# A vision tower on one core: the causal mask of the key scores moves from a TensorE matmul to three GpSimd selections an image

**Profile.** The page is one execution under the profiler, slowest core; times in us unless marked ns, Lnnn a source line. Parts: engine busy times, 40 slices in busy tenths (PEclk is TensorE's granted clock), DMA queues, the critical chain, the costliest instruction groups (busy, mean ns, idle before and its releaser), DMA issues. The chain is left out here.

```text
span 3663.0 us, 73550 instructions
## 1 busy us (share of the span) xinstructions
PE 2995.6 (82%) x27030; PEld 2620.4 (72%) x27030; DVE 1906.8 (52%) x4983; ACT 1329.6 (36%) x2996; POOL 962.1 (26%) x1645
## 2 busy tenths in 40 slices
PE   4688888878887886849999748887888888859999
PEld 3576676766676765749999726666766666659999
DVE  3555565555565654743333246555565665544443
ACT  1333333333333332123333214444444444423333
POOL 3322232322322223740000133333333333100000
PEclk8899999998999996559999859998999999979999
DMA  3555555665555634321121145555555555311111
GB/s 106 93 102 111 102 106 99 105 111 99 98 108 101 109 66 145 112 80 56 58 60 53 53 76 100 102 103 101 101 103 103 107 107 104 69 54 53 45 52 39
DMA packets 378801, 325.18 MB, mean 89 GB/s; under 512 B 51203, under 2 KB 360867, under 8 KB 378499
## 3 DMA queue, kind: packets, MB, share of 16 engines
q1 hardware_dynamic: 369026, 301.78, 40.8%
q0 software_dynamic: 9472, 19.38, 1.9%
HBM read 131.36 MB, written 71.66 MB: 55 GB/s over the span
## 5 line engine op out<-in xcount | busy, mean ns | idle before, releaser
L633 DVE TENSOR_REDUCE a_mx<-a_ps_b 128x2 f32<-128x394 f32 (+1 forms) x1024 | 573.1, 566 | 520.4 <-PE a_ps_b L719 516.7
L445 ACT ACTIVATE a_probs<-a_ps_c 128x394 f32<-128x394 f32 (+1 forms) x1024 | 515.2, 504 | 798.6 <-PE a_ps_c L719 795.4
L714 PE MATMUL a_ps_c<-a_QT,a_KT 99*128 99x197 bf16 (+1 forms) x3072 | 374.0, 232 | 151.3 <-DMA a_QT<-a_mT 150.9
L759 PE MATMUL a_ps_work<-a_xs,a_wqk 128*96 128x394 f32 x1280 | 343.2, 406 | 156.5 <-DVE a_xs L598 95.0
L714 PE MATMUL a_ps_b<-a_KT,a_QT 96*128 96x197 bf16 (+1 forms) x3072 | 370.5, 231 | 24.5 <-DMA a_KT<-a_parts 19.3
L759 PEld LDWEIGHTS a_ps_work<-a_xs,a_wqk 128*96 128x96 f32 x1280 | 222.5, 189 | 226.5 <-DVE a_xs L598 110.5
L714 PEld LDWEIGHTS a_ps_c<-a_QT,a_KT 99*128 99x128 bf16 (+1 forms) x3072 | 209.4, 109 | 242.7 <-DMA a_QT<-a_mT 167.3
L387 POOL TENSOR_TENSOR a_parts<-a_rest,a_parts 96x788 bf16<-96x788 f32 x128 | 205.7, 1607 | 441.1 <-ACT a_parts L469 441.1
L719 PE MATMUL a_ps_b<-a_mask_q,a_ident_b 128*128 128x256 bf16 (+1 forms) x1024 | 311.4, 304 | 0.0
L719 PE MATMUL a_ps_c<-a_mask_k,a_ident_b 128*128 128x256 bf16 (+1 forms) x1024 | 311.0, 304 | 0.0
L714 PEld LDWEIGHTS a_ps_b<-a_KT,a_QT 96*128 96x128 bf16 (+1 forms) x3072 | 250.2, 110 | 65.8 <-DMA a_KT<-a_parts 20.2
(11 more groups left out here) (182 smaller groups left out, 5396.7 us busy)
## 6 DMA issues: line engine op xcount, KB each, us to landing
a_QT<-a_parts SPq DMA_DIRECT2D x768, 73.9 KB
a_KT<-a_parts SPq DMA_DIRECT2D x768, 73.9 KB
a_patches<-in_patches SPq DMA_DIRECT2D x99, 480.0 KB, 8.6
h_attn<-a_y SPq DMA_DIRECT2D x128, 96.0 KB
e_x<-sorted_x SPq DMA_DIRECT2D x37, 288.0 KB, 2.7
sorted_y<-e_y SPq DMA_DIRECT2D x37, 288.0 KB
f_h<-h_attn SPq DMA_DIRECT2D x33, 288.0 KB, 3.0
h_embed<-a_h SPq DMA_DIRECT2D x98, 96.0 KB, 7.1
```

Source lines behind the costliest of these rows:

```text
L445: nc.scalar.activation(dst[:, heads[0]:heads[0] + n], ps_c[k % 2][0:size, 0:n * width].rearrange("p (h q) -> p h q", h=n), ACT.Exp, scale= ...
L633: nc.vector.tensor_reduce(mx[0:size, g, t, heads[0]:heads[0] + n], ps_b[k % 2][0:size, 0:n * width].rearrange("p (h q) -> p h q", h=n), AX ...
L714: mm(bank[0:l1 - l0, n * width:(n + 1) * width], left[0:depth, hd, at + l0:at + l1], right[0:depth, hd, at + r0:at + r1], start=(n == 0), ...
L759: last = mm(ps_work[0:KC, 0:G], wqk[:, ws, c * KC:(c + 1) * KC].bitcast(F32R), xs[:, x, at:at + G].bitcast(F32R), start=(n == 0), stop=(n ...
```

**Starting point.**

- median of 3 runs: 3668.33 us (3664.29 to 3669.64)
- profiled execution: 3664.86 us, span 3663.0 us
- TensorE busy (matmuls / weight loads): 2995.6 / 2620.4 us (82% / 72%)
- VectorE, ScalarE, GpSimd busy: 1906.8, 1329.6, 962.1 us
- first attention, 500 to 700 us: TensorE, GpSimd, granted clock: 163.56, 58.77 us, 0.92
- second attention, 2500 to 2700 us: the same: 165.78, 69.86 us, 0.94
- key-score mask matmuls: 1024, 311.0 us busy, 304 ns each
- TensorE's wait for the maxima's transfer (a_QT<-a_mT), 300 to 1300 us: 83.5 us in 22 waits
- the same, 2250 to 3150 us: 15.6 us in 9 waits
- TensorE's wait for the maxima's split on GpSimd, 2250 to 3150 us: 28.7 us in 26 waits

**Task.**

```python
scores = jnp.einsum('bthd,bshd->bhts', Qh, Kh) / jnp.sqrt(jnp.float32(HEAD_DIM))
mask = jnp.triu(jnp.ones((t, t), bool), k=1)
scores = jnp.where(mask[None, None], -jnp.inf, scores)
attn = jax.nn.softmax(scores, axis=-1)
out = jnp.einsum('bhts,bshd->bthd', attn, Vh).reshape(b, t, d)
...
# second attention
score = jnp.einsum('bhqd,bhkd->bhqk', q, k) / jnp.float32(np.sqrt(dh))
causal = jnp.triu(jnp.ones((S, S), dtype=bool), k=1)
score = score + jnp.where(causal, jnp.float32(NEG), jnp.float32(0.0))
attn = jax.nn.softmax(score, axis=-1)
out = jnp.einsum('bhqk,bhkd->bhqd', attn, v)
```

**Modification.** The mask matmul of the key scores goes. The exponentials of entries that will be masked are computed and stored, and `affine_select` on GpSimd then writes zero over them, in place: heads 0 to 5 of the square corner of `probs0` (6 x 128 elements a partition), heads 6 to 11, and `probs1` (12 x 69). The weighing of an image's values waits for the three selections of that image in place of the last exponential. The row scores keep their mask. The calls of GpSimd's program are interleaved with the selections, and `gather_ahead` has moved against `rotated`.

```diff
--- before.py
+++ after.py
@@ -135,7 +135,6 @@
         ident = sb("ident", [P, P])
         ident_b = sb("ident_b", [P, P], BF16)
         mask_q = sb("mask_q", [P, P], BF16)
-        mask_k = sb("mask_k", [P, P], BF16)
         wqk = sb("wqk", [P, 4, 2 * D])
         wv = sb("wv", [P, 4, D])
         w_in = sb("w_in", [P, 2, 3 * D])
@@ -197,15 +196,16 @@
         v_ps, v_done = sem("v_ps"), sem("v_done")
         sq_ps, max_done, nm_step, nm_done = sem("sq_ps"), sem("max_done"), sem("nm_step"), sem("nm_done")
         mt_ps, mt_done, mrows_in = sem("mt_ps"), sem("mt_done"), sems("mrows_in", 2)
-        sk_ps, exp_done, av_ps, o_done, ot_ps = sem("sk_ps"), sem("exp_done"), sem("av_ps"), sem("o_done"), sem("ot_ps")
+        sk_ps, exp_done, causal, av_ps, o_done, ot_ps = sem("sk_ps"), sem("exp_done"), sem("causal"), sem("av_ps"), sem("o_done"), sem("ot_ps")
         inv_done, on_done, ont_ps, ont_done = sem("inv_done"), sem("on_done"), sem("ont_ps"), sem("ont_done")
         y_ps, hres_in, y_done, y_out = sem("y_ps"), sems("hres_in", 2), sem("y_done"), sems("y_out", 2)
 
         NS = 8
         NK = 2 * NS
-        CONSTS = 14
+        CONSTS = 12
         LN_STEPS = 3
         NM_STEPS = 4
+        SELECTS = 3
         HI, MID, LO = range(3)
         Q_SLOTS = (HI, MID, HI, MID, LO, HI)
         K_SLOTS = (HI, HI, MID, MID, HI, LO)
@@ -340,15 +340,13 @@
 
         @block.gpsimd
         def _(pool):
-            setup = [lambda: nc.gpsimd.memset(mask_q[:], 0.0), lambda: nc.gpsimd.memset(mask_k[:], 0.0),
+            setup = [lambda: nc.gpsimd.memset(mask_q[:], 0.0),
                      lambda: nc.gpsimd.memset(mx[:], 0.0), lambda: nc.gpsimd.memset(neg_half[:], -0.5)]
             setup += [lambda t=t: nc.gpsimd.memset(t[:], 0.0) for t in h_res]
             setup += [lambda t=t: nc.gpsimd.memset(t[:], 1.0) for t in V]
             setup += [lambda t=t: nc.gpsimd.memset(t[SK:P], 1.0) for t in KT]
             setup += [lambda: nc.gpsimd.affine_select(out=mask_q[:], in_=mask_q[:], compare_op=ALU.is_ge, fill=NEG, base=0,
-                                                      pattern=[[-1, P]], channel_multiplier=1),
-                      lambda: nc.gpsimd.affine_select(out=mask_k[:], in_=mask_k[:], compare_op=ALU.is_ge, fill=NEG, base=0,
-                                                      pattern=[[1, P]], channel_multiplier=-1)]
+                                                      pattern=[[-1, P]], channel_multiplier=1)]
             for n, fill in enumerate(setup):
                 at_least(pool, consts, n)
                 fill().then_inc(consts, 1)
@@ -404,6 +402,14 @@
                 nc.gpsimd.tensor_tensor(nm_parts[:, g, :, 2], nm_rest[:], nm_parts[:, g, :, 1], ALU.subtract)\
                     .then_inc(nm_done, 1)
 
+            def causal_weights(i, g, n):
+                if i is not None:
+                    exps, probs = ((3, probs0[g][:, 0:6, 0:P]), (6, probs0[g][:, 6:HEADS, 0:P]), (NS, probs1[g][:]))[n]
+                    pool.wait_ge(exp_done, NK * i + NS * g + exps)
+                    nc.gpsimd.affine_select(out=probs, in_=probs, compare_op=ALU.is_ge, fill=0.0, base=0,
+                                            pattern=[[0, probs.shape[1]], [1, probs.shape[2]]], channel_multiplier=-1)\
+                        .then_inc(causal, 1)
+
             for n in range(2):
                 gather(n)
             for s in range(STEPS):
@@ -412,20 +418,26 @@
                 def gather_ahead(n):
                     if tile_at(s, n) is not None and tile_at(s, n) + 2 < TILES:
                         gather(tile_at(s, n) + 2)
+                causal_weights(v, 1, 2)
                 maxima(o, 1)
+                gather_ahead(0)
                 rotated(i, 0)
-                gather_ahead(0)
                 deviation(tile_at(s, 0))
+                gather_ahead(1)
+                causal_weights(o, 0, 0)
                 rotated(i, 1)
-                gather_ahead(1)
                 third_part(i, 0)
                 deviation(tile_at(s, 1))
+                causal_weights(o, 0, 1)
                 third_part(i, 1)
+                causal_weights(o, 0, 2)
                 gather_ahead(2)
                 maxima(m, 0)
                 deviation(tile_at(s, 2))
                 gather_ahead(3)
+                causal_weights(o, 1, 0)
                 deviation(tile_at(s, 3))
+                causal_weights(o, 1, 1)
 
         @block.scalar
         def _(act):
@@ -711,8 +723,10 @@
                 (l0, l1), (r0, r1), m0 = first if small else big
                 width = r1 - r0
                 for n, hd in enumerate(heads):
-                    mm(bank[0:l1 - l0, n * width:(n + 1) * width], left[0:depth, hd, at + l0:at + l1], right[0:depth, hd, at + r0:at + r1],
-                       start=(n == 0), stop=False, skip_group_check=True)
+                    last = mm(bank[0:l1 - l0, n * width:(n + 1) * width], left[0:depth, hd, at + l0:at + l1],
+                              right[0:depth, hd, at + r0:at + r1], start=(n == 0), stop=(mask is None), skip_group_check=True)
+                if mask is None:
+                    return last
                 span = width - m0 if m0 else min(width, l1 - l0)
                 out = bank[0:l1 - l0, 0:len(heads) * width].rearrange("p (h q) -> p h q", h=len(heads))[:, :, m0:m0 + span]
                 rhs = mask[0:l1 - l0, None, 0:span].broadcast_to([l1 - l0, len(heads), span])
@@ -797,13 +811,13 @@
                 if k % NS == 0:
                     pe.wait_ge(mrows_in[k // NS], 16 * (i + 1))
                 at_least(pe, exp_done, NK * i + k - 1)
-                scores(ps_c[k % 2], k, KT[p], QT[p], SK + MROWS, ((P, TOK), (P, TOK), 0), mask_k, ((0, P), (0, TOK), 0)).then_inc(sk_ps, 1)
+                scores(ps_c[k % 2], k, KT[p], QT[p], SK + MROWS, ((P, TOK), (P, TOK), 0), None, ((0, P), (0, TOK), 0)).then_inc(sk_ps, 1)
 
             def weigh_values(i, g):
                 if i is None:
                     return
                 n = image(i, g)
-                pe.wait_ge(exp_done, NK * i + NS * (g + 1))
+                pe.wait_ge(causal, SELECTS * (n + 1))
                 pe.wait_ge(v_done, n + 1)
                 at_least(pe, ont_done, n)
                 values = V[i % RING]
```

**Outcome.** Slower: a run takes 1.5% more time than it did.

The kernel with the selections takes 3720.59 us (median of four runs, 3711.59 to 3735.18) against 3666.31 us before: ratio 1.0151, 95% interval 1.0116 to 1.0187. It is slower by 54 us.

What follows compares the result with a forecast made beforehand. Both attention phases were taken as bound by TensorE, about 83% busy. Of 130 us of masks, the new wait gives most back; about 30 us remain (second attention 30, first 0 to 15): 3638 us, range 3585 to 3700.

Steps and rivals of the forecast that it cites:

- the masks' worth: Both attention phases: removed mask matmuls save 2.0 us a step, 130 us in all, before the new wait takes its share.
- That TensorE would wait for the third selection, queued behind GpSimd's third part: Weighing of the first image's values: starts about 2.0 us later in the second attention, 1.2 us in the first.
- The old wait for the maxima's split: Second attention, a little after the new wait: 1.2 us of the delay is this wait, then mostly covered; net slip 0.75 us.
- That a mask matmul removed is time gained, as the phase is bound by TensorE: Second attention: 1.13 us of masks saved ahead of the wait and 0.58 us behind it, each step.
- That the clock would stay: TensorE in the attention phases: granted clock stays near its upper level, with no loss counted for it.
- the strongest way to the other side: Selections take 1.7 us, or the new gap lowers the granted clock: either costs 1 us a step more, about 3700 us.
- That GpSimd's added time is otherwise idle time: GpSimd in the attention phases: the selections' added 2.5 us an image falls in time otherwise idle.

**Why the prediction was wrong.**

The prediction said 3638 us, 30 us faster, in a range of 3585 to 3700; measured were 3720.6 us, 54 us slower.

**Main cause.** The selections cost 94 us and the mask matmuls that they replace were worth only 40. With neither mask matmuls nor selections the kernel took 3626.8 us, 40 us under the 3666 before. With the selections issued early enough that TensorE hardly waits for them it took 3673.5 us, 47 us more; with the changed kernel's order, in which the last selection of image 0 is queued behind the third part of the keys, 3720.6 us, another 47 us. This second 47 is the new wait of TensorE with the fall of its clock behind it, less what a shorter hold-up of VectorE gives back in that order. The first 47 is the selections themselves, in part by holding up VectorE. All the loss is in the second attention: 1219 us for 1144 in the profiled executions, while the first gained 27 us.

The forecast had the second attention 31 us shorter, and it was 75 us longer, 106 us apart. Profiled executions, one of each kernel, split this roughly. About 52 us are the masks' worth: 1.71 us in each of 32 steps, 55 us, were counted, and leaving the matmuls out shortened the phase by 3 us (1141 for 1144). About 24 us are the clock: with the gap filled the phase took 1195 us for 1219. Some 30 us are left: those 1195 us are 54 above the 1141 without selections, where 0.75 us a step, 24 us, had been allowed for the wait.

- **That TensorE would wait for the third selection, queued behind GpSimd's third part: right.** Forecast were waits of 2.0 us a step in the second attention and 1.2 us in the first; the trace shows 2.2 and 1.4. A selection of 828 elements takes 1.00 us, forecast 0.85. The old wait for the maxima's split, a little later in the step, was covered as forecast: 28.7 us in 900 us of the second attention before, none that the profile lists after. In the first attention the wait cost less than forecast, as it stands in part where TensorE waited before: its wait for the maxima's transfer fell from 83.5 to 40.2 us in 1000 us, and the phase gained 27 us where 0 to 15 were forecast.
- **That a mask matmul removed is time gained, as the phase is bound by TensorE: this step failed in the second attention, and it is the largest miss.** Counted were 1.13 us ahead of the wait and 0.58 us behind it in each step, 1.71 of the 2.0 us that the masks were given. With the matmuls gone and nothing in their place that phase took 1141 us against 1144, and the same two kernels with their tile loads issued later gave 1145 against 1140. The time was spent again: in 850 us the wait for the maxima's transfer grew from 14.7 to 40.9 us, three waits for results of VectorE and GpSimd grew by 14 us together, and the clock went from 0.95 to 0.93. A phase 83% busy was taken to be bound by TensorE's stream, but its steps were bound by other engines' results as well. In the first attention the removal brought 36 us, close to 1.35 us in each of 32 steps (43 us) as forecast.
- **That the clock would stay: this step failed.** The fall of the clock was named only as the strongest way to the other side, at about 3700 us, and it came. In the step shown TensorE's clock falls from 1.00 to 0.50 behind the wait of 2.2 us and stays there for 5.5 us, about 2.7 us of lost work, while the forecast gave the step a gain of 1 us. Over the phase it fell from 0.95 to 0.89. With filler matmuls in the gap it was 0.95 again and the kernel 20 us faster, though it did more. So the fall alone does not carry the time from 3638 to 3720: even with the clock kept the kernel was 35 us slower than before.
- **That GpSimd's added time is otherwise idle time: this failed.** The three selections of an image take 2.8 us, forecast 2.5. GpSimd had room, but VectorE's normalisation stood still beside it. With the selection moved ahead of the third part it took 1486 ns on average for 376 without selections. A hold of like size made of VectorE's own work, without selections, cost 29 us. In the changed kernel itself the normalisation took 689 ns for 380, a smaller hold, and what that cost there is not shown.

What stays open: the rest of the 47 us that the selections cost with hardly a wait for them, some 18 us (3673.5 less 3655.7), which is less than the runs of either kernel spread, and by which wait VectorE's lateness reaches TensorE. Filling TensorE's gap ahead of the maxima moved the time by 7 us, less than its runs spread. Also open is what binds a step of the second attention so that 2 us of removed matmuls do not shorten it. That it is the wait for the maxima's transfer was not put to the test: issuing the tile loads behind that transfer left this wait at 35.2 us for 40.9 in the second attention, and its gain of 27 to 29 us, with or without the mask, fell in the first.

**What to carry to other kernels.**

Price a new wait on a busy TensorE with the stretch at the lower clock that follows it: here 2.2 us of waiting was followed by 2.7 us of lost work in the step shown, of which filling the gap gave back 0.6 us a step (20 us in 32 steps). Work moved to GpSimd's idle time is free only if VectorE has time to stand still beside it (1486 ns for 376 here), and only if its place in GpSimd's queue is ahead of whatever its consumer does not need. Before counting removed matmuls as gain, run the kernel with them left out: here that showed 40 us of 130.

**What the runs showed of the hardware that was not expected.**

- The gaps of 1.4 us at the same place in the first attention left no such mark on the phase's mean: the clock there was 0.93 after and 0.92 before. The gaps of 2.2 us in the second took it from 0.95 to 0.89.
- GpSimd's selection of float32 ran at 889 ns for 768 elements in the second attention and 1045 ns in the first, and 1002 and 993 ns for 828: about 1.2 ns an element, where a fill took 0.9 (1379 ns for 1536).
- VectorE's tensor_scalar and scalar_tensor_tensor over 192 elements were stretched to means of 1486 and 1290 ns where the selection ran directly ahead of the third part, while its reductions out of PSUM (558 ns) and its batch statistics (361 ns) kept their mean times.
